# An attention loop rebuilt: four units in flight in place of three, transposes by DMA in place of TensorE

## Chip, cores and metric

One core of one Trainium2 chip. The metric is the time of one launch in microseconds, the median of several runs of the same program. The profile shows one execution of its own.

## What is computed

64 images of 36 patches and 64 texts of 128 tokens make sequences of 164 rows, 192 wide. Two attention layers and an MLP work on them. The first attention normalises queries and keys by head and all 64 sequences pass it; the second has two variants of weights, for the first 32 sequences and for the last. Cut to what matters:

```python
h = concat([tokens(x, W), txt], axis=1)                   # (64, 164, 192)
# attention A, on the layer norm of h; 12 heads of 16
q, k, v = heads(ln(ln(h)) @ W_qkv + b_qkv)
q, k = ln(q) * qn_g + qn_b, ln(k) * kn_g + kn_b
h = h + softmax(q @ k.T * 0.25) @ v @ W_proj + b_proj
# attention L (sequences 0..31) and S (32..63)
nl = ln(ln(h)) * g + b
a = softmax(q @ k.T * 0.25) @ v @ w_proj + b_proj         # no norm of the heads
x = ln(h) + a
out = h + x + gelu(ln(x) @ w_fc1 + b_fc1) @ w_fc2 + b_fc2 # S: a weighted sum of three widths
```

## The kernel before

**Tiling.** Two sequences make a pair of three chunks of 128 rows: chunks 0 and 1 hold the 128 text tokens of either, chunk 2 the 36 patches of both, at rows 0 and 64. A *unit* is one pair in one attention layer: 64 units, 0 to 31 of kind A, 32 to 47 of kind L, 48 to 63 of kind S. After them a second loop does the MLP for 32 pairs.

**Precision.** A float32 operand is split in a float16 "high" part and a float16 rest ("low"), both laid side by side, so that one matmul over 128 rows adds up the products. For a head the 64 columns of `qs` or `ks` hold the high part, the rest and the shift (the negated maximum of its row of scores, itself in two parts). Each of these tiles must be turned, so that the 64 or 128 columns lie on the partitions: `xs` into `xt`, `ks` into `kT`, `qs` into `qT`, after the maxima `qs` once more into `qT`, and `os_` into `ou`.

**Steps.** All engines walk the same function `step(n, ...)`, each with its own list written out by hand (L377 on SyncE, L502 on GpSimd, L700 on ScalarE, L1062 on VectorE, L1434 on TensorE); `run_steps` (L246) rolls equal pairs of steps into a hardware loop. An engine executes its list in order and waits on semaphores. In step n three units are under way: unit n gets its scores, exponentials and the product with v (PV); unit n-1 is normalised (`o_transposes`, `o_norm`) and projected (`proj`, `adds`); unit n+1 gets q, k and v (`qk_product`, `v_product`, head norm) and its transposes; of unit n+2 x is loaded, normalised (`x_stats`, `x_norm`) and turned.

**Scores twice.** A unit's scores are 12 tiles, tile t = 4 c + g of chunk c and three heads. `max_scores` (queries on the partitions, line L1342) lets VectorE take the row maxima (`maxes`, L1027). `shift` (L1031) writes them into `qs`, TensorE turns `qs` again, and `exp_scores` (keys on the partitions, L1342 too) gives the shifted scores, whose exponentials ScalarE writes to `probs` (`exps`, L678). A text tile (t up to 7) is three matmuls, an image tile (t of 8 to 11) six.

**Transposes.** All of them are matmuls against an identity, into the banks `TP`: `transposes_rows` (L1235, 9 matmuls) and `transposes_heads` (L1245, 24 matmuls), with the copies out of PSUM behind them: L1015 and L1020 on VectorE, L668 and L605 on ScalarE.

**Banks.** `SM` (0, 1) takes the scores for the maxima and then PV, `SE` (2, 3) the scores for the exponentials, then the normalisation and the projection, `TP` (4, 5) the transposes, `G0` and `G1` (6, 7) q, k, v. So `max_scores` of a unit waits for the copy of PV of the unit before (L1352), and `exp_scores` for its sum with the residual (L1359).

## Time and profile before

| what | value |
|---|---|
| median of 3 runs | 2505.75 us |
| lowest and highest | 2501.44 and 2534.77 us |
| the profiled execution, its own time | 2539.27 us |
| its span | 2537.5 us |
| mean granted TensorE clock | 0.916 |

The span goes from the first to the last instruction of the profiled execution; 1.8 us lie around it. Attention takes it up to some 2043 us, the MLP loop the rest. Durations below come from this execution, which is 1.3% longer than the median of the runs.

### The profile page before, as it was taken

What the parts mean: (1) busy time and instruction counts of PE and PEld (TensorE: products, weight loads), DVE (VectorE), ACT (ScalarE), POOL (GpSimd) and SP (SyncE); (2) the same over time, 40 slices, a digit from 0 to 9 for tenths busy, and PEclk for the clock granted to TensorE, in tenths of its full rate; (3) what the DMA queues carried; (4) which work ended last, traced back from release to release, by engine and by line L of the source; (5) the groups of instructions that cost most, each with busy time, mean ns of one, the idle gap of its engine ahead of it and who ended that gap; (6) DMA issues with size and microseconds to landing.
All of it is one profiled execution on the core that took longest, in us unless ns stands there. A gap on an engine that the chain in (4) does not pass through costs nothing.

```text
span 2537.5 us, 70748 instructions
## 1 busy us (share of the span) xinstructions
PE 2192.8 (86%) x26960; PEld 1501.9 (59%) x26960; DVE 1789.6 (71%) x4023; ACT 1454.4 (57%) x2786; POOL 802.2 (32%) x828
## 2 busy tenths in 40 slices
PE   4498988888888888989999999999999858788888
PEld 3255555555555555556666666666666546667777
DVE  5767677767777777776676676676676446679998
ACT  0356666656666665666556556556556434457777
POOL 1222222222222222222222222222222145566775
PEclk9889898979889888899999999999999778999999
DMA  2000000000000000000000000000000012221110
GB/s 88 5 15 20 19 19 19 19 19 19 19 19 19 19 19 19 14 21 24 20 23 23 19 22 26 21 20 28 19 19 23 11 49 60 60 61 49 40 44 29
DMA packets 56574, 68.36 MB, mean 27 GB/s; under 512 B 6688, under 2 KB 43552, under 8 KB 56352
## 3 DMA queue, kind: packets, MB, share of 16 engines
q1 hardware_dynamic: 56480, 67.05, 8.3%
q8 instruction: 65, 1.06, 0.2%
q14 instruction: 29, 0.24, 0.0%
HBM read 40.09 MB, written 26.94 MB: 26 GB/s over the span
## 4 chain that ended last, share of the span: by engine, by line
PE 62%; issue 12%; ACT 10%; DVE 9%; POOL 5%; DMA 1%; ACTq 0%; DVEq 0%; SPq 0%; POOLq 0%
PE bank L1342 16%; PE bank L1232 14%; PE bank L1251 7%; PE bank L1380 5%; PE bank L1398 4%; PE bank L1254 4%; PE bank L1411 4%; ACT probs L678 3%; PE bank L1230 3%; PE bank L1552 2%; DVE negmax L1027 2%; DVE hvar L971 2%; POOL resb L544 2%; ACT sq L632 1%; POOL probs L555 1%
## 5 line engine op out<-in xcount | busy, mean ns | idle before, releaser
L1027 DVE TENSOR_REDUCE negmax<-bank 128x3 f32<-128x492 f32 (+1 forms) x768 | 480.4, 665 | 280.7 <-PE bank L1342 272.7
L678 ACT ACTIVATE probs<-bank 128x492 f32<-128x492 f32 (+1 forms) x768 | 411.0, 591 | 58.8 <-PE bank L1342 56.5
L1342 PE MATMUL bank<-kT,qT 64*128 64x164 f16 (+3 forms) x3072 | 279.3, 247 | 115.5 <-DVE negmax L1027 79.7
L1342 PE MATMUL bank<-qT,kT 64*128 64x164 f16 (+3 forms) x3072 | 307.0, 243 | 64.1 <-ACT probs L678 48.6
L1342 PEld LDWEIGHTS bank<-kT,qT 64*128 64x128 f16 (+3 forms) x3072 | 143.7, 100 | 266.3 <-DVE negmax L1027 139.8
L1342 PEld LDWEIGHTS bank<-qT,kT 64*128 64x128 f16 (+3 forms) x3072 | 157.1, 99 | 211.8 <-ACT probs L678 150.8
L1552 PE MATMUL bank<-w_fc,probs 128*128 128x192 f16 (+5 forms) x3456 | 233.0, 226 | 27.9 <-DVE outb L1150 13.5
L1552 PEld LDWEIGHTS bank<-w_fc,probs 128*128 128x128 f16 (+1 forms) x3456 | 217.2, 105 | 45.9 <-POOL probs L555 13.7
L770 ACT ACTIVATE gT<-bank,b_fc 128x328 f32<-128x328 f32 x384 | 184.5, 537 | 99.2 <-PE bank L1531 80.8
L489 POOL TENSOR_TENSOR os_<-on,os_ 128x192 f16<-128x192 f32 x64 | 35.1, 548 | 651.1 <-ACT os_ L698 651.1
L613 ACT ACTIVATE qk<-bank 128x384 f32<-128x384 f32 x192 | 94.4, 492 | 200.7 <-PE bank L1232 200.7
L689 ACT ACTIVATE oT<-bank 128x384 f32<-128x384 f32 x128 | 63.2, 494 | 219.1 <-PE bank L1398 219.1
L1015 DVE COPY qT<-bank 128x984 f16<-128x984 f16 x128 | 85.9, 671 | 134.7 <-PE bank L1254 133.3
L458 POOL TENSOR_TENSOR rstd<-ve,neghalf 128x6 f32<-128x6 f32 x64 | 92.9, 1452 | 256.7 <-DVE ve L932 256.7
L1380 PE MATMUL bank<-probs,v 128*32 128x164 f32 x3072 | 169.8, 325 | 0.0
L668 ACT ACTIVATE qT<-bank 128x984 f16<-128x984 f16 x64 | 63.4, 991 | 185.3 <-PE bank L1254 185.3
L1251 PE MATMUL bank<-idh,qs 128*128 128x128 f16 x1536 | 155.2, 248 | 4.1 <-DVE kT L1020 2.7
L1232 PE MATMUL bank<-w_qkv_A,xt 128*128 128x384 f16 (+1 forms) x960 | 156.3, 299 | 0.0
L1159 DVE TENSOR_TENSOR probs<-gT,probs 128x328 f16<-128x328 f32 x128 | 102.2, 798 | 66.4 <-ACT probs L780 64.6
L605 ACT ACTIVATE ou<-bank 128x768 f16<-128x768 f16 (+1 forms) x128 | 76.3, 648 | 106.6 <-PE bank L1241 106.6
L555 POOL TENSOR_TENSOR probs<-gT,probs 128x328 f16<-128x328 f32 x128 | 116.0, 913 | 47.2 <-ACT probs L780 47.1
L1251 PEld LDWEIGHTS bank<-idh,qs 128*128 128x128 f16 x1536 | 112.1, 113 | 21.6 <-issue 4.6
(220 smaller groups left out, 4548.4 us busy)
## 6 DMA issues: line engine op xcount, KB each, us to landing
h_scratch<-outb SPq DMA_DIRECT2D x32, 288.0 KB, 2.1
hin<-h_scratch SPq DMA_DIRECT2D x32, 288.0 KB, 2.8
x_scratch<-outb SPq DMA_DIRECT2D x32, 288.0 KB, 2.1
hin<-in_txt SPq DMA_DIRECT2D x32, 192.0 KB, 2.4
x2in<-x_scratch SPq DMA_DIRECT2D x32, 192.0 KB
h1in<-h_scratch SPq DMA_DIRECT2D x32, 192.0 KB
out<-outb SPq DMA_DIRECT2D x32, 192.0 KB
patches<-in_patches SPq DMA_DIRECT2D x32, 100.0 KB, 2.2
```

The source lines that it names most:

```text
L555: nc.gpsimd.tensor_tensor(gL[b][:, 1, :], gF[i % 2][:, 1, :], gH[b][:, 1, :], ALU.subtract).then_inc(m_lp, 1)
L678: nc.scalar.activation(probs[0:rows, c, heads_of(g), :], SE[t % 2][0:rows, 0:HG * SEQ].rearrange("p (h s) -> p h s", h=HG), ACT.Exp).then_ ...
L770: nc.scalar.activation(gF[i % 2][:, j, :], bank[j][:, 0:TOK], ACT.Gelu, bias=b_fc1[:, row, t:t + 1], scale=1.0 / WS).then_inc(m_g, 1)
L1027: V.tensor_reduce(out=negmax[0:rows, c, heads_of(g)], in_=SM[t % 2][0:rows, 0:HG * SEQ].rearrange("p (h s) -> p h s", h=HG), op=ALU.max, a ...
L1159: V.tensor_tensor(gL[b][:, 0, :], gF[i % 2][:, 0, :], gH[b][:, 0, :], ALU.subtract).then_inc(m_ld, 1)
L1232: last = mm(out, lhs[:, t, :], w[:, slot, cols], start=i == 0 and bias is None, stop=i == 4)
L1251: tr(half(TP[b])[:, t * SEQ:t * SEQ + TXT], src[:, H * b + 2 * t:H * b + 2 * t + 2, :].rearrange("p a k -> p (a k)"), idh[:, :])
L1254: last = tr(half(TP[b])[:, t * SEQ + TXT:(t + 1) * SEQ], src[r:r + IMG, 2 * H + 2 * t:2 * H + 2 * t + 2, :] .rearrange("p a k -> p (a k)") ...
L1342: last = mm(bank_of[t % 2][q:q + m, cols], lhs[r:r + BLK, h // 2, o:o + m], rhs[r:r + BLK, h // 2, SEQ * b:SEQ * (b + 1)], start=True, sto ...
L1380: mm(SM[b][q:q + 32, g * SEQ:(g + 1) * SEQ], v1[u][:, b, h, :], probs[:, b, h, :], start=g == 0, stop=False, tile_position=(0, q), skip_gr ...
L1398: last = mm(SM[b][q:q + 32, g * SEQ:(g + 1) * SEQ], v1[u][r:r + IMG, 2, h, :], probs[r:r + IMG, 2, h, :], start=False, stop=g == 2, tile_p ...
L1552: last = mm(yacc[c][0:r, 0:ch], g[b][:, j, c * P:c * P + r], w[:, slot, t, :], start=i == 0 and j == 0 and g is gH and slot == 0, stop=i = ...
```

## The change

**Transposes by DMA.** `transposes_rows`, `transposes_heads` and all their copies out of PSUM are gone from the attention loop. SyncE issues a `dma_start_transpose` from SBUF to SBUF in their place: `turn_rows` (one DMA, 128 x 1152 float16) and `turn_heads` (one of 128 x 1536 and two of 48 x 768). `released` waits for a semaphore before each. All stand in SyncE's one queue: in step n the shifted q of unit n, k of n+1, o of n-1, q of n+1, x of n+2.

**Four units in flight.** `max_scores` runs a step early: step n holds the exponentials of unit n, the maxima of n+1, `qk_product` of n+2, `v_product` of n+1 and the projection of n-1. `qs`, `negmax`, `mv`, `ve` and `rstd` get two buffers each. The projection moves in among the exponentials, and PV's image rows (`pv_images`) to the end of the step.

**Banks.** PV accumulates in `TP`, which also takes the normalisation and the tokens; the projection goes to `SM`; `SE` holds only scores for exponentials. Score semaphores are one for each bank. `max_scores` for n+1 waits for `adds` of n-1.

**Moved work.** The addition of `shifts` goes from VectorE to GpSimd (`head_shift`), and the three residual norms of kinds L and S too (`residual_norm`). The table for Ln and Exp is loaded once. `prepare_fc2` moves ahead of the loop. The MLP loop is the same; its inputs now lie in buffers that attention has used.

```diff
-        O_BANK = (SE[0], SE[1], SE[0])
-        Y_BANK = ((SE[1], 0), (SE[1], D), (SE[0], 0))
+        O_BANK = (TP[0], TP[1], TP[0])
+        Y_BANK = ((SM[0], 0), (SM[0], D), (SM[1], 0))
...
+            def turn_heads(src, dst, s_done):
+                sp.dma_start_transpose(dst[:, :, :, 0:TXT].rearrange("p b t n -> p (b t) n"),
+                                       src[:, 0:2 * H, :].rearrange("p g k -> p (g k)")).then_inc(s_done, 16)
+                for b in range(2):
+                    r = IMG_AT[b]
+                    sp.dma_start_transpose(dst[:, b, :, TXT:RUN],
+                                           src[r:r + IMG_PAD, 2 * H:3 * H, :].rearrange("p g k -> p (g k)"))\
+                        .then_inc(s_done, 16)
...
+            def turn_shifted_q(n):
+
+                released(s_ml, at(n, 1, 1))
+                turn_heads(qs[par(n)], qT[par(n)], s_qs[par(n)])
...
+            def head_shift(n, k):
+
+                if k != "A":
+                    return
+                pool.wait_ge(s_qkn, at(n, 1, 1))
+                nc.gpsimd.tensor_tensor(qk[:, :, :, :], qk[:, :, :, :],
+                                        shifts[:, :, :].unsqueeze(2).to_broadcast([P, 2, C, D]),
+                                        ALU.add).then_inc(s_qkb, 1)
...
+            nc.scalar.preload_act_table_set("natural_log_exp_and_others")
...
+            def step(n, K):
+                if K[-1]:
+                    o_transposes(plus(n, -1), 0)
+                    o_transposes(plus(n, -1), 1)
+                if K[1]:
+                    v_product(plus(n, 1), K[1], (0, 1))
+                if K[2]:
+                    tok(plus(n, 2), K[2])
+                if K[-1]:
+                    o_transposes(plus(n, -1), 2)
+                if K[0]:
+                    exp_scores(plus(n, 0), (1,))
+                    exp_scores(plus(n, 0), (0,))
+                if K[1]:
+                    v_product(plus(n, 1), K[1], (2,))
+                if K[0]:
+                    exp_scores(plus(n, 0), (2, 3, 4, 5))
+                    pv_text(plus(n, 0), 0, None)
+                    exp_scores(plus(n, 0), (6,))
+                if K[-1]:
+                    proj(plus(n, -1), K[-1], K[0], K[1], (0, 1))
...
+                if K[1]:
+                    max_scores(plus(n, 1), (0, 1))
...
+                if K[2]:
+                    qk_product(plus(n, 2), K[2], 2)
+                if K[1]:
+                    max_scores(plus(n, 1), (9,))
+                    max_scores(plus(n, 1), (8,))
+                if K[0]:
+                    exp_scores(plus(n, 0), (11,))
+                    pv_text(plus(n, 0), 1, K[2])
+                if K[1]:
+                    max_scores(plus(n, 1), (11,))
+                    max_scores(plus(n, 1), (10,))
+                if K[0]:
+                    pv_images(plus(n, 0))
```

SyncE's queue in two steps near the change from L to S before: a load and a store in each.

```order
L368 DMA hin0<-h1_scratch 128x576
L372 REGISTER_ALU
L374 ISA
L374 DMA x2_scratch<-outb1 128x576
L359 REGISTER_ALU
L368 ISA
L368 DMA hin1<-h1_scratch 128x576
L372 REGISTER_ALU
L374 ISA
L374 DMA x2_scratch<-outb0 128x576
```

After, a step of kind L written out behind the change of kind: the load, then `qT1<-qs1` the shifted q of unit n, `kT0` and `qT0` k and q of n+1, `ou` the output of n-1, `xt` x of n+2, and the store.

```order
L382 DMA hin1<-h1_scratch 128x576
L397 DMA_TRANSPOSE qT1<-qs1 128x12x128
L401 DMA_TRANSPOSE qT1<-qs1 128x6x48 x2
L397 DMA_TRANSPOSE kT0<-ks 128x12x128
L401 DMA_TRANSPOSE kT0<-ks 128x6x48 x2
L393 DMA_TRANSPOSE ou<-os_ 128x9x128
L397 DMA_TRANSPOSE qT0<-qs0 128x12x128
L401 DMA_TRANSPOSE qT0<-qs0 128x6x48 x2
L393 DMA_TRANSPOSE xt<-xa 128x9x128
L389 DMA x2_scratch<-outb0 128x576
```

A step's queue has grown from two entries to thirteen. The plain q of unit n+1 stands behind o of n-1, k and the shifted q.

On TensorE, from the end of the maxima into the exponentials of an L step before (`w_prj_L` is the projection of n-1, `idh,qs` the transposes of the shifted q of unit n, `w_qkv_L` the v product, `qT,kT` the scores for the exponentials):

```order
L1232 MATMUL bank<-w_prj_L,ou 128x192 x15
L1364 ISA
L1251 MATMUL bank<-idh,qs 128x128 x6
L1254 MATMUL bank<-idh,qs 128x36 x6
L1251 MATMUL bank<-idh,qs 128x128 x6
L1254 MATMUL bank<-idh,qs 128x36 x6
L1293 REGISTER_ALU
L1230 MATMUL bank<-b_row_L,both_rows 128x192
L1232 MATMUL bank<-w_qkv_L,xt 128x192 x5
L1230 MATMUL bank<-b_row_L,both_rows 128x192
L1232 MATMUL bank<-w_qkv_L,xt 128x192 x5
L1342 MATMUL bank<-qT,kT 128x164 x12
```

After, from the first exponential tiles to the first image tile (`qT,kT` scores for exponentials of unit n, `kT,qT` scores for the maxima of n+1):

```order
L1364 MATMUL bank<-qT,kT 128x164 x12
L1409 REGISTER_ALU
L1395 MATMUL bank<-probs,v_1 32x164 x12
L1364 MATMUL bank<-qT,kT 128x164 x3
L1442 REGISTER_ALU
L1445 REGISTER_ALU
L1312 MATMUL bank<-w_prj_L,ou 128x192 x10
L1364 MATMUL bank<-qT,kT 128x164 x3
L1312 MATMUL bank<-w_prj_L,ou 128x192 x5
L1372 REGISTER_ALU
L1379 REGISTER_ALU
L1364 MATMUL bank<-kT,qT 128x164 x6
```

The identity matmuls are gone, the projection stands between exponential tiles 6 and 7, and the maxima of the next unit follow in the same step.

On VectorE, around the last maxima of an A step before (`hvar` and `newton` belong to the head norm of unit n+1, `negmax` to unit n, L1059 is `adds` of n-1, L1015 a copy of turned heads):

```order
L1027 TENSOR_REDUCE negmax<-bank 100x3
L1035 CAST qs<-negmax 128x36
L1036 REGISTER_ALU
L1037 TENSOR_TENSOR qs<-negmax,qs 128x36
L1055 ISA
L1058 ISA
L1059 SCALAR_TENSOR_TENSOR outb<-bank,resb 128x192 x3
L1014 REGISTER_ALU
L1015 COPY qT<-bank 128x6x164
L982 SCALAR_TENSOR_TENSOR newton<-hrstd 128x72
L984 REGISTER_ALU
L985 TENSOR_TENSOR newton<-newton,hvar 128x72
```

After (`hvar`, `newton` and `qk` belong to unit n+2, `negmax` and `qs` to n+1):

```order
L1057 TENSOR_REDUCE hvar<-sq 128x72
L1064 TENSOR_SCALAR hve<-hvar 128x72
L1107 REGISTER_ALU
L1108 TENSOR_REDUCE negmax<-bank 100x3
L1071 SCALAR_TENSOR_TENSOR newton<-hrstd 128x72
L1074 REGISTER_ALU
L1075 TENSOR_TENSOR newton<-newton,hve 128x72
L1076 REGISTER_ALU
L1077 SCALAR_TENSOR_TENSOR hrstd<-newton,hrstd 128x72
L1086 TENSOR_TENSOR qk<-qk,hrstd 128x1152
L1108 TENSOR_REDUCE negmax<-bank 100x3
L1118 CAST qs<-negmax 128x36
```

The refinement and the product of the head norm, which came behind the shift, now stand between the last two maxima and ahead of the shift.

## Rows read from the trace of the kernel before

**Rows 1.** The page: busy time, and the chain that ended last, by engine

```profile
PE 2192.8 (86%) x26960; PEld 1501.9 (59%) x26960; DVE 1789.6 (71%) x4023; ACT 1454.4 (57%) x2786; POOL 802.2 (32%) x828
...
PE 62%; issue 12%; ACT 10%; DVE 9%; POOL 5%; DMA 1%; ACTq 0%; DVEq 0%; SPq 0%; POOLq 0%
```

**Rows 2.** SyncE's queue in order of time: first and last store of stage A

```profile
161.19 0.36 SPq L374 DMA_DIRECT2D h_scratch<-outb  x1
...
1166.36 0.34 SPq L374 DMA_DIRECT2D h_scratch<-outb  x1
```

**Rows 3.** Line L374, stores of stages L and S: first and last start

```profile
L374 SPq DMA_DIRECT2D x_scratch<-outb x32: 333/350/357, 1193.2 to 2043.1; - x32
```

**Rows 4.** Windows: two A steps, one L step; the first row names the columns

```profile
core 0: us, PE busy (x) PEld busy (x) DVE busy (x) ACT busy (x) POOL busy (x), PEclk, DMA share, GB/s
913.20:975.60 62.40, 54.92 (x699) 36.33 (x698) 47.03 (x98) 40.45 (x72) 17.81 (x16) 0.94 0.06 19
...
1466.70:1494.20 27.50, 25.56 (x340) 16.96 (x338) 18.78 (x45) 15.91 (x30) 6.26 (x7) 0.94 0.06 21
```

**Rows 5.** Timeline of TensorE in one L step: start, length, group

```profile
1468.43 0.40 PE L1342 MATMUL bank<-qT,kT 64*128 64x164 f16 x6
...
1475.15 0.49 PE L1380 MATMUL bank<-probs,v 128*32 128x164 f32 x8
...
1475.57 1.10 PE L1342 MATMUL bank<-qT,kT 64*100 64x164 f16 x12
...
1484.42 0.33 PE L1230 MATMUL bank<-b_row_L,both_rows 128*128 128x384 f16 x1
...
1485.49 0.48 PE L1342 MATMUL bank<-kT,qT 64*128 64x164 f16 x6
```

**Rows 6.** The same timeline: the transposes of the keys' heads, and what follows them

```profile
1472.88 0.51 PE L1251 MATMUL bank<-idh,ks 128*128 128x128 f16 x6
...
1474.32 0.90 PE L1342 MATMUL bank<-qT,kT 64*36 64x164 f16 x11
```

**Rows 7.** Windows around the projection of an L step, columns as in rows 4

```profile
1491.10:1493.40 2.30, 2.30 (x16) 2.19 (x16) 1.76 (x6) 0.92 (x1) 0.00 (x0) 0.50 0.00 0
```

**Rows 8.** The chain of an A step: the square of q and k, the next maximum

```profile
904.47 1.17 ACT sq L632
...
908.30 0.67 DVE negmax L1027
```

**Rows 9.** Timeline of VectorE, an A step: the refinement and the head norm

```profile
914.18 0.50 DVE L982 SCALAR_TENSOR_TENSOR newton<-hrstd 128x72 f32<-128x72 f32 x1
...
915.25 1.36 DVE L992 TENSOR_TENSOR qk<-qk,hrstd 128x1152 f32<-128x1152 f32 x1
```

**Rows 10.** Timeline of VectorE, an L step: the last two maxima and the shift

```profile
1490.46 1.40 DVE L1027 TENSOR_REDUCE negmax<-bank 100x3 f32<-100x492 f32 x2 [0.45 <-PE bank L1342]
...
1492.18 0.32 DVE L1037 TENSOR_TENSOR qs<-negmax,qs 128x36 f16<-128x36 f32 x1
```

**Rows 11.** Timeline, an A step: from the keys' high part to q's low part

```profile
918.10 1.20 ACT L653 ACTIVATE ks<-qk 128x1152 f16<-128x1152 f32 x1
...
922.31 0.76 DVE L1007 SCALAR_TENSOR_TENSOR qs<-qk,qs 128x576 f16<-128x576 f32 x1
```

**Rows 12.** Groups of instructions, costliest first

```profile
L1027 DVE TENSOR_REDUCE negmax<-bank 128x3 f32<-128x492 f32 (+1 forms) x768 | 480.4, 665 | 280.7 <-PE bank L1342 272.7
L678 ACT ACTIVATE probs<-bank 128x492 f32<-128x492 f32 (+1 forms) x768 | 411.0, 591 | 58.8 <-PE bank L1342 56.5
...
L483 POOL TENSOR_TENSOR qk<-qk,gains 128x1152 f32<-128x1152 f32 x32 | 83.7, 2616 | 38.4 <-ACT sq L632 38.4
```

**Rows 13.** DMA issues: size and median time from issue to landing

```profile
probs<-in_attn_W_qkv SPq DMA_DIRECT2D x1, 576.0 KB, 4.2
probs<-in_ffn_w_qkv SPq DMA_DIRECT2D x1, 576.0 KB, 6.4
...
columns<-in_columns SPq DMA_DIRECT2D x1, 14.5 KB, 1.8
```

More of the change, by code:

```diff
@@ L39 @@
 TILES = C * NHG
+IMG_PAD = 48
+RUN = TXT + IMG_PAD
+AHEAD, BEHIND = 2, 1
+PROJ_AT, PROJ_LAG, TOK_LEAD = 0, 2, 3
 WS = 64.0
@@ L244, in kind, with kinds_at @@
             return "A" if n < PAIRS else "L" if n < PAIRS + LARGE else "S"
+        def kinds_at(n):
+            return {i: kind(n + i) for i in range(-BEHIND, AHEAD + 1)}
         def run_steps(eng, step):
-            n = -2
-            while n <= UNITS:
-                kinds = [kind(n + i) for i in (-1, 0, 1, 2)]
+            n = -AHEAD
+            while n < UNITS + BEHIND:
+                K = kinds_at(n)
                 end = n
-                while [kind(end + i) for i in (-1, 0, 1, 2)] == kinds:
+                while end < UNITS + BEHIND and kinds_at(end) == K:
                     end += 1
                 pairs = (end - n) // 2
-                if n < 2 or n % 2 or pairs < 2:
-                    step(n, n % 2, *kinds)
+                if n < BEHIND + 2 or n % 2 or pairs < 2:
+                    step(n, K)
                     n += 1
@@ L1105, in _ @@
+            prepare_fc2()
             dve.wait_ge(s_zero, 1)
@@ new lines, in exp_scores, with text_heads @@
+            def exp_scores(n, tiles):
+                u = par(n)
+                for t in tiles:
+                    if t < 2:
+                        pe.wait_ge(s_qs[u], at_parity(n, 48))
+                    if t >= 2 or later(n, 1):
+                        pe.wait_ge(s_ex[t % 2], at(n, TILES // 2, t // 2))
+                    score_tile(n, t, SE, kT[u], qT[u]).then_inc(s_st[t % 2], 1)
+            def text_heads(u, b, heads):
+                for h in heads:
+                    g, q = h // 4, 32 * (h % 4)
+                    last = mm(TP[b][q:q + 32, g * SEQ:(g + 1) * SEQ], v1[u][:, b, h, :], probs[:, b, h, :],
+                              start=g == 0, stop=False, tile_position=(0, q), skip_group_check=True)
+                return last
```

807 lines of the change are left out of this document (381 added, 426 removed).

## The prediction

> **What bounds the kernel now.** I read the page first. TensorE is busy for 86% of the span and carries 62% of the chain that ended last, ahead of 12% "issue", 10% ScalarE and 9% VectorE [rows 1]. An average says little here, so next comes the length of a step, from SyncE's stores: kind A goes from 161.19 to 1166.36 us in 31 steps, 32.4 us each, and kinds L and S from 1193.2 to 2043.1 in 31 steps, 27.4 each [rows 2, 3]. The loop is 1880 us of the execution's 2539.27, and only it changes. Then the windows: in an L step of 27.5 us TensorE is busy for 25.6, VectorE 18.8, ScalarE 15.9; in two A steps of 62.4 us TensorE 54.9, VectorE 47.0, ScalarE 40.5 [rows 4]. So L is close to bound by TensorE. A has 3.7 us a step in which TensorE stands, and the chain shows where: from the square of q and k to the next maximum 3.8 us pass on ScalarE and VectorE, with no TensorE among them [rows 8].
>
> **What goes.** One `transposes_heads` of 24 matmuls takes 1.44 us (1472.88 to 1474.32) [rows 6]. A step has three, and 18 matmuls of `transposes_rows`, by proportion 1.08 us. TensorE loses 5.4 us and keeps 20.2 in L and 22.1 in A. Five copies leave VectorE and five ScalarE, with the shift addition and the table loads in A; neither engine was the bound in rows 4, so I count nothing for them by themselves. If TensorE were the only limit, the step would be 20 to 22 us. It will not be, because a ring of waits replaces the copies.
>
> **What comes: SyncE's queue.** I count the ring from the moment when the shift of unit n is written to `qs`. SyncE then turns the shifted q of n, k of n+1, o of n-1 and q of n+1, in this order, and only then may the maxima of n+1 begin. The trace of before has no DMA that transposes, so the price is bounded by rows. A `turn_heads` moves 384 + 2 x 72 = 528 KB, a `turn_rows` 288 KB. 14.5 KB land in 1.8 us, 576 KB in 4.2 [rows 13]: 4.3 ns a KB over a fixed 1.8 us. That makes 2.3 us in the queue for a `turn_heads` and 1.2 for a `turn_rows`, and 1.8 more to land. From below the DMA costs only its issue, 0.35 us [rows 2], three times: 1.05 us. From above, the 576 KB that landed in 6.4 us behind others [rows 13] give 4.6 us over the fixed part, 4.2 for 528 KB. I take 2.3, the row that had its queue nearly to itself, and keep 1.05 and 4.2 for the range. Three heads and one rows, 8.1, and 1.8 to land make 9.9 us. The queue also waits: k and q need high and low parts first, which before took from 918.10 to 923.07, 5.0 us [rows 11]; after, the keys' high part starts about 1.2 us behind the shift, on either kind: in A the addition now on GpSimd (2.6 us by the product of the same shape, L483 [rows 12]) begins 1.3 us before the shift is done, in L PV's copies come first. So q can be turned from 6.2 us on, and o, whose path through ScalarE and GpSimd ends at about the same time, stands before it. I add 1.4 us for this: **11.3 us** from shift to the first maximum. The other way round the ring is shorter: shifted q lands after 2.3 + 1.8 = 4.1 us, then exponential tiles 0 to 5 at 0.59 us [rows 12] and a v copy, about 4.1, then projection and sum, 1.5: 9.7 us.
>
> The Trainium skill's page DMA: Bandwidth & Descriptors, section Latency and other measured facts, gives transposing DMAs an effective 261 GB/s; by that a `turn_heads` would take 2.1 us and a step be some 0.6 us shorter, 40 us in all. No row of before can show it.
>
> **From the first maximum to the end of `qk_product`.** TensorE runs 8 text tiles for maxima (0.40 us a pair), 3 image tiles (1.10 a pair) and three chunks of q and k (1.07 each, 1484.42 to 1485.49) [rows 5]: 1.6 + 1.65 + 3.2 = 6.45 us. VectorE's eight maxima of 0.67 us [rows 12] fit beside it. With waits **7.0 us**.
>
> **From there to the next shift.** L: TensorE has five more image tiles and eight PV heads (0.49) [rows 5], 3.2 us. Tiles 11 and 10 come last, so both maxima (0.67 each) follow, then the shift (1491.86 to 1492.50, 0.64) [rows 10]: 5.2, with waits **5.5 us**. A: copy and square come first, 0.6 us to the start of the square; from it to the next maximum 3.8 us as before [rows 8]; then a maximum 0.67, the refinement 1.07 and the product 1.36 (914.18, 915.25) [rows 9], the last maximum 0.67 and the shift 0.64: **8.8 us**. Here the change hurts itself: the head norm of n+2 now stands ahead of the shift of n+1 on VectorE, and behind that shift wait SyncE's whole queue and all exponentials.
>
> **The sum.** L: 11.3 + 7.0 + 5.5 = 23.8 us. A: 11.3 + 7.0 + 8.8 = 27.1 us. A ring added from pieces is always too short: small waits between engines, and a clock that falls when TensorE stands. I add 6%: 25.2 and 28.7. Against 27.4 and 32.4 that saves 2.2 x 31 = 68 and 3.7 x 31 = 115 us, 185 with the step between. PV's image rows at the end of the step and the o transposes lie in TensorE's wait for the shifted q and cost nothing while it lasts; without that cover they are some 3 us. The residual norms on GpSimd (three small operations in L) are hidden by its idle time, 21 of 27.5 us [rows 4]; they would cost about 1.5. `prepare_fc2` ahead of the loop may cost some us once. 2539.3 - 185 = 2354 us in the profiled execution's own time. This stands 1.3% above the median of the runs, so the forecast is 2354 / 1.0134 = 2323, rounded **2325 us**.
>
> **Rivals.**
> *Slow transposes (slower).* The mechanism is the queue of SyncE, at the wait for the plain q of n+1. With 4.2 us for a heads transpose and 2.3 for a rows transpose the link is 3 x 4.2 + 2.3 + 1.8 = 16.7 us. L becomes 29.2 and A 32.5, with the 6% 31.0 and 34.5: +59 to +177 us, 2564 to 2680, middle 2620. It decides from where the saved time is gone: 1.06 x (link + 12.5) = 27.4 gives a link of 13.3 us in L, a heads transpose of 3.3 us; in A 3.7. For it speaks that thirteen DMAs a step replace two and none of this kind was seen; against it that the DMA engines are only 6% busy in both windows [rows 4].
> *Better overlap (faster still).* Without the 6% the steps are 23.8 and 27.1, 276 us saved, 2233; with the low price the turn of q starts at 6.2 and the link is 9.1 us, 21.6 and 24.9, 412 saved, 2099. Between them 2200. For it: TensorE keeps only 20 to 22 us of work. Against: the ring has hardly any slack in A.
> *The clock takes it back (about the same).* In the projection of an L step the granted clock is 0.50, the lower level, 1.2 GHz, though TensorE is busy for all of that window [rows 7]. After the change TensorE stands for some 3 us a step, waiting for the shifted q. If a quarter of its 9.7 us on the ring runs at the lower level, a step is 2.4 us longer: 27.6 and 31.1, 34 us saved, 2472. Against: the slack ends in the exponentials, where ScalarE sets the pace and a slow TensorE costs little.
> *Transposes block by block.* 16.5 blocks of 128 x 128 in a `turn_heads`, 9 in a `turn_rows`: if each paid the 1.8 us of a small DMA [rows 13] in turn, a step would spend 67.5 x 1.8 = 122 us in the queue, 64 steps 7.8 ms, some 8400 us in all. No row speaks for it but that none excludes it. The Trainium skill's page VectorE: DVE Perf Modes, section The three transpose paths, gives 1309 ns for one 128 x 128 block by DMA against 390 ns on TensorE; were that paid for every block, a step's queue would be 88 us, and the kernel 6300 us.
>
> **Chances.** Forecast 0.50, better overlap 0.17, slow transposes 0.17, the clock 0.13, block by block 0.03. A measurement of this kernel can tell about 2% from no change, so within 2% is 2456 to 2556. Faster: the forecast, the better overlap and a third of the clock case, less a little of the forecast's tail, 0.70. Slower: the slow transposes and the blocks, 0.20. The same: 0.10. The range goes from the better overlap, 2180, to just above the middle of the slow transposes, 2640; the forecast's own is 2240 to 2430.
>
> **What would show it.** Stores 28 to 29 us apart in A and 25 in L. About 5.4 us less busy TensorE a step. The landing of a `turn_heads`' first DMA near 3.5 us, and TensorE's longest wait at the first exponential tile, released by `qT`, not by `negmax`. The first tile for the maxima waits for `qT` too. Wrong would be: a heads transpose above 3.3 us; a step bound by TensorE with no wait for a DMA; a granted clock well under 0.9 with stores as far apart as before; or a change in the MLP loop's 490 us.

## The result and the profile after

The changed kernel takes 2846.56 us (median of 4 runs, 2827.51 to 2848.56); beside it the kernel before took 2517.82 us (4 runs, 2501.44 to 2534.77). The ratio is 1.129, with a 95% interval of 1.118 to 1.139: slower, where 2325 us were forecast, and above the end of the forecast's range, 2640. The profiled execution of after is one of 2848.56 us, with a span of 2846.7 and a mean granted clock of 0.725 (0.916 before).

The page of after, its busy times, the granted clock in 40 slices, the DMA packets and queue, and the chain that ended last, to be held against [rows 1]:

```profile
PE 2218.8 (78%) x21200; PEld 1384.0 (49%) x21200; DVE 1620.7 (57%) x3575; ACT 1201.2 (42%) x2402; POOL 987.8 (35%) x954
...
PEclk9866666666666666666776667666677667989999
...
DMA packets 632057, 209.89 MB, mean 74 GB/s; under 512 B 582176, under 2 KB 619040, under 8 KB 631840
...
q1 hardware_dynamic: 631968, 208.70, 35.9%
...
PE 40%; SPq 20%; DVE 15%; issue 11%; DMA 8%; POOL 5%; ACT 2%; DVEq 0%; POOLq 0%; ACTq 0%
```

TensorE has 5760 matmuls fewer and is busy 26 us longer. SyncE's queue, which had 0% of the chain, has 20%, and the DMAs, which had 1%, have 8. The clock row stands at 6 and 7 through the attention loop and at 9 in the MLP loop.

SyncE's timeline, the stores: the first and the last of kind A, then the first and the last of L and S.

```profile
197.39 0.56 SPq L389 DMA_DIRECT2D h_scratch<-outb  x1
1348.88 0.58 SPq L389 DMA_DIRECT2D h_scratch<-outb  x1
1379.87 0.60 SPq L389 DMA_DIRECT2D x_scratch<-outb  x1
2356.65 0.34 SPq L389 DMA_DIRECT2D x_scratch<-outb  x1
```

A step of A takes 37.1 us (32.4 before), one of L or S 31.5 (27.4) [rows 2, 3]. The span is 309.2 us longer, and the stores share that out: 36.2 us before the first store, 146.3 in the 31 A steps, 4.2 between the kinds, 126.9 in the 31 steps of L and S, and 4.4 less behind the last store. So nearly all of it is the step, and the MLP loop has no part in it.

The windows of one step of A and of most of one of L (to be read with [rows 4]):

```profile
1042.46:1080.03 37.57, 29.25 (x256) 16.98 (x256) 21.86 (x44) 15.23 (x30) 11.56 (x9) 0.64 0.38 75
1590.00:1621.25 31.25, 25.95 (x248) 14.46 (x245) 15.06 (x36) 11.84 (x22) 9.33 (x10) 0.67 0.45 89
```

The L window leaves out the first 1.3 us of its step. The whole step, from one turn of the shifted q to the next (1588.69 to 1621.25), is 32.56 us, one of the longer ones; TensorE is busy in it for 26.87 us, with 72 transposes of heads and 18 of rows gone, at a mean clock of 0.69: what it saves in instructions it gives back in clock. VectorE and ScalarE are half idle. No compute engine is the bound over the whole step. The DMA engines moved 89 GB/s at a share of 0.45. That is where SyncE's queue comes in. Its timeline in that L step, from the written shift on:

```profile
1588.69 1.46 SPq L397 DMA_TRANSPOSE qT<-qs  x1
1590.21 2.84 SPq L401 DMA_TRANSPOSE qT<-qs  x2
1593.47 1.43 SPq L397 DMA_TRANSPOSE kT<-ks  x1
1594.95 2.87 SPq L401 DMA_TRANSPOSE kT<-ks  x2
1598.09 1.28 SPq L393 DMA_TRANSPOSE ou<-os_  x1
1599.69 1.27 SPq L397 DMA_TRANSPOSE qT<-qs  x1
1601.02 3.02 SPq L401 DMA_TRANSPOSE qT<-qs  x2
1604.36 1.30 SPq L393 DMA_TRANSPOSE xt<-xa  x1
```

The queue is full for 17 us of the step, with gaps of 0.4 us at most, and the eleven transposing DMAs hold it for 1.3 to 1.5 us each (the pairs of 48 x 768 on the average of their two), the one of 128 x 1536 and the one of 48 x 768 alike. TensorE's timeline of the same step, where it waits, and the three chunks of q and k:

```profile
1594.33 0.62 PE L1364 MATMUL bank<-qT,kT 64*128 64x164 f16 x6 [2.85 <-DMA qT<-qs]
...
1601.11 1.78 PE L1312 MATMUL bank<-w_prj_L,ou 128*128 128x192 f16 x10 [0.51 <-DMA ou<-os_]
...
1605.40 0.66 PE L1364 MATMUL bank<-kT,qT 64*128 64x164 f16 x5 [1.07 <-DVE outb L1144]
1609.65 1.81 PE L1312 MATMUL bank<-w_qkv_L,xt 128*128 128x384 f16 x5
1612.20 1.81 PE L1312 MATMUL bank<-w_qkv_L,xt 128*128 128x384 f16 x5
1614.77 1.13 PE L1312 MATMUL bank<-w_qkv_L,xt 128*128 128x384 f16 x5
```

From these two views come the three pieces of the ring in L: link 1588.69 to 1605.40, 16.7 us; middle to 1615.9, 10.5; tail to the next turn of the shifted q at 1621.25, 5.3. The profile puts the wait of the first tile for the maxima down to the sum of the projection (`outb`), which itself waited for `ou` from the queue. But that sum ended at 1604.72, 0.68 us before the tile. The last DMA of the plain q was issued at 1602.8 and landed 2.4 us later, at 1605.2:

```profile
L401 SPq DMA_TRANSPOSE qT<-qs x2: 1252/1489/1726, 1601.0 to 1602.8; - x2
...
DMA to landing us min/median/max: 2.4/2.7/3.0
```

In the A step it is the same: the sum ends at 1058.43, q's last DMA lands at about 1058.9, the tile starts at 1059.05. So by these times the plain q comes last, and the projection half a us ahead of it. In A the pieces are 16.7 us (1042.4 to 1059.05), 10.5 and 10.3. A chunk of q and k takes 1.81 us where it took 0.98 at the upper clock.

The tail of A has something of its own. VectorE's and GpSimd's timelines of A at the shift:

```profile
1076.70 0.67 DVE L1108 TENSOR_REDUCE negmax<-bank 100x3 f32<-100x492 f32 x1
1077.47 2.11 DVE L1118 CAST qs<-negmax 128x36 f16<-128x36 f32 x1
1079.62 0.32 DVE L1120 TENSOR_TENSOR qs<-negmax,qs 128x36 f16<-128x36 f32 x1
```

```profile
1076.86 2.62 POOL L582 TENSOR_TENSOR qk<-qk,shifts 128x1152 f32<-128x1152 f32 x1 [2.78 <-DVE qk L1086]
```

The cast writes 36 elements a partition and takes 2.11 us while GpSimd's addition of `shifts` runs; its 64 instances took 16.1 us before and take 73.9 now.

### The profile page after: what moved, and what is told of

Read it like the earlier page. It is cut to its first block, busy times and chain, and to the rows that moved or that the text cites. A ratio compares the mean times of both kernels' runs of the same rounds, so it can differ in the third digit from the quotient of the medians.

```text
span 2846.7 us, 59859 instructions
## 1 busy us (share of the span) xinstructions
PE 2218.8 (78%) x21200; PEld 1384.0 (49%) x21200; DVE 1620.7 (57%) x3575; ACT 1201.2 (42%) x2402; POOL 987.8 (35%) x954
## 4 chain that ended last, share of the span: by engine, by line
PE 40%; SPq 20%; DVE 15%; issue 11%; DMA 8%; POOL 5%; ACT 2%; DVEq 0%; POOLq 0%; ACTq 0%
PE bank L1364 16%; PE bank L1312 15%; SPq L401 13%; DMA ou<-os_ 7%; SPq L397 6%; DVE negmax L1108 4%; PE bank L1310 3%; DVE qs L1118 3%; PE bank L1572 2%; POOL resb L654 2%; DVE qk L1086 2%; DVE hvar L1057 1%; POOL probs L665 1%; PE bank L1551 1%; PE bank L1395 1%
## 5 line engine op out<-in xcount | busy, mean ns | idle before, releaser
L1364 PE MATMUL bank<-qT,kT 64*128 64x164 f16 (+3 forms) x3072 | 448.9, 315 | 215.5 <-DMA qT<-qs 184.9
L1364 PE MATMUL bank<-kT,qT 64*128 64x164 f16 (+3 forms) x3072 | 378.2, 283 | 90.1 <-issue 38.5
L1364 PEld LDWEIGHTS bank<-qT,kT 64*128 64x128 f16 (+3 forms) x3072 | 219.0, 121 | 402.0 <-issue 172.4
L1144 DVE SCALAR_TENSOR_TENSOR outb<-bank,resb 128x192 f32<-128x192 f32 x192 | 62.7, 354 | 411.0 <-PE bank L1312 410.6
L1312 PE MATMUL bank<-w_qkv_A,xt 128*128 128x384 f16 (+1 forms) x960 | 247.1, 419 | 0.0
L573 POOL TENSOR_TENSOR qk<-qk,gains 128x1152 f32<-128x1152 f32 x32 | 84.4, 2638 | 370.0 <-ACT sq L734 370.0
L1312 PEld LDWEIGHTS bank<-w_qkv_A,xt 128*128 128x128 f16 x960 | 134.6, 141 | 65.5 <-issue 55.2
L1436 PE MATMUL bank<-idf,oT 128*128 128x128 f32 x576 | 121.1, 337 | 53.0 <-ACT oT L798 50.8
L550 POOL TENSOR_SCALAR resb<-hin,mv,rstd 128x192 f32<-128x192 f32 x96 | 96.0, 1011 | 141.6 <-issue 92.1
L1395 PEld LDWEIGHTS bank<-probs,v 128*32 128x32 f32 x3072 | 100.3, 137 | 54.8 <-issue 17.3
```

Source lines behind the costliest of these rows:

```text
L1312: last = mm(out, lhs[:, t, :], w[:, slot, cols], start=i == 0 and bias is None, stop=i == 4)
L1364: last = mm(bank_of[t % 2][q:q + m, cols], lhs[r:r + BLK, o:o + m], rhs[r:r + BLK, b, h // 2, 0:SEQ], start=True, stop=True)
L1395: last = mm(TP[b][q:q + 32, g * SEQ:(g + 1) * SEQ], v1[u][:, b, h, :], probs[:, b, h, :], start=g == 0, stop=False, tile_position=(0, q), ...
L1436: last = tr(O_BANK[c][:, g * P:(g + 1) * P], oT[:, g, c, :], idf[:, :])
```

## The experiments

Twelve kernels. The first four ran on one chip (before: 2548.02 us, one run), the next four together (2528.01, 13 runs), then two (2530.43, 17 runs) and two (2533.18, 11 runs). Step lengths are always (last minus first store) / 31 of the profiled execution: A, and L with S. Where no number of runs is given there was one. "Less" and "more" are against the 2846.56 us of the changed kernel, which was not run again beside them; the kernel before, which was, moved by 30 us from one group of runs to the next, so a difference of that size shows nothing by itself, and the step lengths carry the argument. The kernels without the image-row DMAs and those with all or two of the heads transposes on TensorE also clear `qT` and `kT` once at the start, on GpSimd, which puts their first step 7.2 us later (94.9 in place of 87.7 us).

**What a transposing DMA costs.** A kernel of its own with SyncE alone: eight transposes of each size back to back, then four of each with a wait for landing between; nothing of the reference is computed.

```diff
+SIZES = ((16, 128), (48, 768), (48, 1536), (128, 128), (128, 768), (128, 1152), (128, 1536), (128, 2304))
+                for i in range(TOGETHER):
+                    sp.dma_start_transpose(d[:, i, :, :], src[0:r, 0:c]).then_inc(s, 16)
+                sp.wait_ge(s, 16 * TOGETHER)
```

> A kernel of its own that computes nothing and only issues transposing DMAs from SBUF to SBUF on SyncE's queue: 16x128, 48x768, 48x1536, 128x128, 128x768, 128x1152, 128x1536, 128x2304 (rows x columns, float16), first eight of each size back to back, then four of each that wait for their own landing. 'Price per DMA': all sizes up to 128x1536 are 1.2 to 1.5 us apart. 'Price per byte' (the prediction's 4.3 ns a KB): 0.1 us for 16x128, 0.3 for 48x768, 1.7 for 128x1536, 2.5 for 128x2304.

Measured: the group of that line in one window for each size, 128 x 128, 128 x 1536 and 128 x 2304 of the second part (duration min/median/max in ns):

```profile
L37 SPq DMA_TRANSPOSE dst128x<-src x4: 1095/1101/1120, 159.7 to 166.6; - x4
...
L37 SPq DMA_TRANSPOSE dst128x<-src x4: 1274/1360/1430, 189.8 to 200.4; - x4
...
L37 SPq DMA_TRANSPOSE dst128x<-src x5: 1439/2679/2695, 204.0 to 221.4; - x5
```

One block costs the queue 1.10 us, twelve blocks 1.36, eighteen 2.68 (the last window holds one of the size before, its 1439); 16 x 128 costs 1.09 and 48 x 768 1.19. Landing takes 2.2 us for the smallest and 4.5 for the largest. Back to back it is much the same up to 9 blocks (1.23 for 128 x 128, 1.38 for 128 x 1152) and 1.75 for 128 x 1536. So up to about nine blocks the price is one for each instruction and hardly one for its bytes: `turn_heads` with three instructions costs three such prices, 4.35 us in after's trace.

**The six image-row DMAs left out.** Both 48 x 768 DMAs of every `turn_heads` go; the image columns of `qT` and `kT` stay zero.

```diff
-                for b in range(2):
-                    r = IMG_AT[b]
-                    sp.dma_start_transpose(dst[:, b, :, TXT:RUN],
-                                           src[r:r + IMG_PAD, 2 * H:3 * H, :].rearrange("p g k -> p (g k)"))\
-                        .then_inc(s_done, 16)
```

> The changed kernel without the two small transposing DMAs of every turn_heads: the image columns of q and k stay zero, 5 of 11 transposing DMAs are left in a step, and 396 of 540 tiles of 16 x 128. Theory 'price per DMA': each holds SyncE's queue for 1.3 to 1.4 us whatever its size, so a turn_heads takes 1.4 in place of 4.4 us, the link from shift to first maximum falls from 16.7 to 8 or 9 us, and a step is 6 to 8 us shorter: 2350 to 2450 us in all. Theory 'price per byte': the queue loses 27% of its time, 4 us a step, about 2650. Rival 'the clock alone': the link shrinks, but TensorE's pieces remain long at a granted clock of 0.65, and less than 3 us a step is gained.

Measured: 2410.9 us, 436 less; A 30.6, L and S 24.2, 6.6 and 7.3 us a step less. The time is that of the price per DMA. (By bytes the DMAs left out are 108 of 540 blocks, 20% and not 27, which takes the other theory still farther off.) Six DMAs of 1.44 are 8.6 us of queue. But not all of the 7.3 came off the queue directly. TensorE's timeline in a step at the change from L to S shows the middle:

```profile
1530.14 0.53 PE L1361 MATMUL bank<-kT,qT 64*128 64x164 f16 x4 [0.24 <-issue]
...
1533.03 0.98 PE L1309 MATMUL bank<-w_qkv_S,xt 128*128 128x384 f16 x5
...
1536.74 1.10 PE L1361 MATMUL bank<-kT,qT 64*100 64x164 f16 x12
```

The shift was done at 1517.08, so the link is 13.1 us, 3.6 less than in after, and the middle 6.6, 3.9 less. A chunk of q and k takes 0.98 us again, its time at the upper clock: the granted clock is 0.50 from 1524 to 1530 and 1.00 from 1531 to 1536. In this step that was half of the gain. Over the whole run the mean of these matmuls in L and S falls from 450 and 439 ns to 340; in A from 481 to 358, where some steps still have the middle at 0.50.

The link did not fall to the 8 or 9 us expected: in this step and the five behind it, it is 11.5 to 14 us. The queue is no longer full there. Here the turn of o waits for `os_`, which GpSimd ends at 1522.84, and the plain q stands behind it and is issued at 1524.53, 7.5 us behind the shift. Its landing comes on top: 5.5 us here, at 1530.0, right ahead of the tile, and 3.7 by the median of the run. From 1524 to 1530 the share of the DMA engines is 1.01.

**One more small DMA a step.** Of the keys' image rows into a buffer that nobody reads.

```diff
                 turn_heads(ks, kT[par(n)], s_kt[par(n)])
+                sp.dma_start_transpose(spare[:, :, :], ks[IMG_AT[0]:IMG_AT[0] + IMG_PAD, 2 * H:3 * H, :]
+                                       .rearrange("p g k -> p (g k)")).then_inc(s_kt[par(n)], 16)
```

> The changed kernel with one more transposing DMA of 48x768 a step, of the keys' image rows into a buffer that nobody reads, between the keys' and o's in SyncE's queue; the next write of the keys waits for it too. Theory (the queue is the ring in every step): 1.45 us more a step, 64 steps, 93 us: 2940 us, stores 38.5 apart in A and 32.9 in L and S. Rival (the ring runs through the landing or through the compute engines, and the queue has slack behind the keys): under 30 us more.

Measured: 2909.37 us, 63 more; A 37.7 (+0.6), L and S 32.6 (+1.1). The queue is on the path in both, in L and S with three quarters of a DMA's price and in A with two fifths. The full 93 us of the theory did not come; the rival's 30 was passed. Why A pays less was not looked into.

**Filler matmuls ahead of the first exponential tile.** 28 of 128 x 128, whose results nobody reads, in TensorE's wait for the shifted q.

```diff
+                    filler(plus(n, 0), 28)
                     exp_scores(plus(n, 0), (1,))
```

> The changed kernel with 28 more matmuls of 128 x 128 on TensorE in every step, whose result nobody reads, just ahead of the first exponential tile, where TensorE waits for the shifted q (3 us at a granted clock of 0.64). Theory 'clock': the work keeps the granted clock up, a chunk of q and k takes 1.1 to 1.3 us in place of 2.56, the middle part of the ring falls from 10.5 to 7.5 us, and the whole to 2650 to 2700 us, though TensorE does more. Rival 'queue alone': the clock may rise, but the step stays at 37.5 and 31.4 us, or grows by what the filler exceeds the wait.

Measured: 2848.63 us, no change; A 36.95, L and S 31.5. Windows of an A step: the exponentials, the projection, and from the first maximum to the end of the second chunk of q and k (after the span of the window the busy times of PE, PEld, DVE, ACT and POOL, then the granted clock, the DMA share and GB/s). First the changed kernel:

```profile
1048.00:1054.50 6.50, 5.89 (x51) 3.38 (x51) 1.57 (x4) 4.11 (x8) 2.81 (x4) 0.50 0.69 129
1054.50:1059.00 4.50, 3.21 (x18) 2.18 (x18) 0.98 (x3) 1.16 (x2) 0.82 (x2) 0.50 0.71 120
1059.00:1069.50 10.50, 10.45 (x60) 4.78 (x60) 5.18 (x8) 2.84 (x6) 1.00 (x1) 0.53 0.32 85
```

Then with the filler, the same places:

```profile
1041.50:1048.00 6.50, 4.79 (x51) 2.69 (x51) 1.65 (x4) 4.58 (x9) 3.30 (x4) 0.76 0.70 129
1048.00:1052.50 4.50, 3.21 (x18) 2.18 (x18) 0.98 (x3) 0.58 (x1) 0.35 (x1) 0.50 0.71 120
1052.50:1063.00 10.50, 10.42 (x60) 4.76 (x60) 5.18 (x8) 2.83 (x6) 1.04 (x1) 0.53 0.33 85
```

In the changed kernel the clock falls in the wait for the shifted q (1044.50 to 1048.00: TensorE busy for 0.34 us, mean clock 0.58). The filler lifted the clock of the exponentials from 0.50 to 0.76, and the projection then only waited longer for `ou` (1.14 us instead of 0.34). But the clock fell again within that window: it is 0.94 from 1044.0 to 1045.6 and 0.50 from 1045.8 on, ahead of the wait for `ou`, which ends at 1048.37. It stays there through the middle, which is as long as it was. So the run shows that a faster clock among the exponentials buys nothing while the queue sets the link. The clock of the middle it did not reach, and so did not test.

**The head addition back on VectorE**, behind the shift of the unit ahead.

```diff
-                    head_shift(plus(n, 1), K[1])
...
                     shift(plus(n, 1))
+                if K[2]:
+                    head_shift(plus(n, 2), K[2])
```

> The changed kernel with the addition of the shifts (head_shift) back on VectorE, behind the shift of the maxima. Theory 'port': in an A step GpSimd's addition (2.62 us) runs beside VectorE's cast of the maxima, which takes 2.11 us there and 0.26 in an L step; without it the shift is written 1.85 us earlier, the queue of SyncE starts that much earlier, and an A step falls from 37.5 to about 35.7 us; L stays at 31.4. The whole: about 2790 us. Rival 'the length of the cast is a wait that something else sets': A stays at 37.5 and the whole within 10 us of 2847.

Measured: 2760.68 us, 86 less; A 34.5 (-2.7), L and S 31.4. The cast's 64 instances are back at 16.0 us:

```profile
L1116 DVE CAST qs<-negmax 128x36 f16<-128x36 f32 x64 | 16.0, 250 | 6.6
```

The theory holds, and A fell by more than its 1.85. 58 us of the 86 are the cast itself; the rest was not taken apart.

**The head norm behind the shift**, the addition still on GpSimd. The edit is VectorE's order alone, but the addition waits for the head norm and so moves behind the shift too.

```diff
-                if K[2]:
-                    head_refine(plus(n, 2), K[2])
-                    head_norm(plus(n, 2), K[2])
                 if K[1]:
                     maxes(plus(n, 1), (11,))
                     shift(plus(n, 1))
+                if K[2]:
+                    head_refine(plus(n, 2), K[2])
+                    head_norm(plus(n, 2), K[2])
```

> The changed kernel with all its DMAs, and only VectorE's order in kind A changed: the refinement and the product of the head norm of n+2 stand behind the shift of n+1. Theory (in the ring of the changed kernel every microsecond ahead of the shift counts): the shift comes 2.05 us sooner after the second-last maximum, and the slow cast of 2.1 us no longer meets GpSimd's addition, another 1.8; the keys are then final some 2 us later than SyncE's queue wants them, which gives that much back. Net 1.5 to 2.5 us an A step: 34.6 to 35.6 apart, 2770 to 2800 us. Rival (the queue alone sets A's step, as TensorE's filler suggested): A still 36.5 or more, 2825 us or more.

Measured: 2766.58 us (2 runs), ratio to before 1.094 (1.086 to 1.102); A 34.55 (-2.6), L and S unchanged; the cast is at 253 ns. The time lies a little past the theory's far end. But this run takes two costs away at once, and the run before, which kept the head norm ahead of the shift and only freed the cast, gained as much in A (2.7 us). So in the ring of the changed kernel nothing is seen to be won by the order itself beyond the collision; the last two runs below measure the order apart.

**The shifted q back on TensorE.**

```diff
-                if K[0]:
-                    turn_shifted_q(plus(n, 0))
...
                     o_transposes(plus(n, -1), 1)
+                if K[0]:
+                    shift_transposes(plus(n, 0))
```

> The changed kernel with one of the three heads transposes of a step, that of the shifted q, back on TensorE: 24 matmuls into the two PSUM banks of the exponential scores, one copy on VectorE and one on ScalarE; k, q and the rows keep their DMAs. Theory (SyncE's queue is the ring, each transposing DMA holds it 1.3 to 1.45 us): three DMAs, 4.35 us, leave the queue ahead of the keys. The keys' low part is ready some 3 us behind the shift in an L step and 2 us in an A step, so 1.7 and 2.6 us a step are won and not 4.35: stores about 29.8 us apart in L and S and 34.5 in A, some 2715 us. Rival (TensorE's path, where 24 matmuls of 1.4 us come back, is as long as the queue's): no gain, 2850 us.

Measured: 2738.71 us, 108 less; A 35.3 (-1.9), L and S 29.9 (-1.6). L as worked out: 4.35 us leave the queue, but the keys' DMA starts only 3.0 us behind the shift (1607.65 to 1610.65 in one step). A gained less than its 2.6, and why is open.

**All heads on TensorE**, rows by DMA, the rebuilt order kept.

```diff
+                if K[1]:
+                    k_transposes(plus(n, 1))
...
+                if K[1]:
+                    q_transposes(plus(n, 1))
```

> The changed kernel with all three heads transposes of a step back on TensorE (72 matmuls, three copies on VectorE and three on ScalarE a step); only the two rows transposes stay DMAs, and the rebuilt order of the loop stays. Theory (the loss is the DMA transposes alone): TensorE is busy some 24.5 us a step in L at the upper clock, the link from the shift to the next maximum is gone, stores 27 us apart in L and S and 31 to 32 in A: 2480 to 2540 us, as before the change or a little under. Rival (the rebuilt order itself loses, with PV's image rows late and the head norm ahead of the shift): stores 29 or more apart in L, 34 in A, 2620 us or more.

Measured: 2609.08 us, 237 less; L and S 27.4, as before the change; A 33.3, above the expected 31 to 32. The page's clock row:

```profile
PEclk9868888888888888889999998888989879989999
```

L decides for the theory. For A neither had it right, and the whole missed the theory's 2540 by 69 us: what was left is the cast, as the next run shows.

**All heads on TensorE and the addition on VectorE**: two edits shown above, together.

```diff
+                    k_transposes(plus(n, 1))
...
+                    q_transposes(plus(n, 1))
...
-                    head_shift(plus(n, 1), K[1])
...
                     shift(plus(n, 1))
+                if K[2]:
+                    head_shift(plus(n, 2), K[2])
```

> As e6_all_heads_on_tensor, and the head-norm addition of kind A taken from GpSimd to VectorE, behind the shift of the unit ahead of it, as in e1_head_shift_on_dve. Theory: the port cost found in e1 (2.6 us an A step, of which the ring through SyncE was part) does not need the DMA ring: 1 to 2 us less an A step than e6, 30 to 60 us less in all, which puts it under the kernel before. Rival: without the queue the shift is no longer on the longest path and the addition only takes VectorE's time: no gain over e6 within 15 us.

Measured: 2523.48 us (10 runs), ratio to before 0.9965 (0.992 to 1.001); A 30.6, 2.7 less than in the run above, L and S 27.15. The gain, 86 us, is larger than the 30 to 60 expected and as large as it was with all the DMAs: the collision costs A 2.7 us a step in either ring. With these two edits out, the whole loss is gone, and nothing that could be told is won.

**The keys alone by DMA**, on top of the last one.

```diff
-                    k_transposes(plus(n, 1))
...
+                if K[1]:
+                    turn_k(plus(n, 1))
```

> As e10_all_on_tensor_shift_on_dve, with one heads transpose of a step, that of the keys, put back on SyncE's DMAs; q and the shifted q stay on TensorE. Theory (a transposing DMA costs only where its queue is on the path; e10's step is bound by TensorE): the keys' DMAs start some 3 us behind the shift, take 4.35 and land 2.7 later, 10 us in all, while the first tile for the maxima comes 14 us behind the shift in e10's L step (1600.1 to 1614.1). So 24 matmuls, 1.2 to 1.4 us a step, leave TensorE's path and nothing takes their place: 64 steps, 60 to 90 us less than e10, 2430 to 2465 us, a ratio to before of 0.965 to 0.975. Rival (the rows of o behind the keys in the queue now come late for the projection, or the clock gives the gain back): 2500 or more, ratio 0.99 or above.

Measured: 2526.5 us (12 runs), ratio 1.000 (0.997 to 1.003); A 31.4, L and S 27.0. The theory falls. The keys' DMAs are hidden as said, but TensorE's time did not fall. Windows of 1500 to 1900 us, first without and then with the keys' DMAs:

```profile
1500.00:1900.00 400.00, 352.09 (x4638) 230.94 (x4639) 235.03 (x573) 221.32 (x403) 136.35 (x147) 0.92 0.19 44
```

```profile
1500.00:1900.00 400.00, 351.46 (x4378) 226.21 (x4378) 238.65 (x572) 212.23 (x393) 133.63 (x143) 0.88 0.29 63
```

260 matmuls fewer in 400 us, the same busy time: 351.5 instead of 352.1. The granted clock went from 0.92 to 0.88. TensorE's waits only changed places: those for the exponentials went from 4.0 to 16.5 us, those for `xt` from 14.0 to 3.9 and those for q's low part from 15.7 to 11.9; all of them together are 47.3 and 46.5. So in L the second half of the rival, the clock gives it back, is what fits; its first half doesn't, since waits for `ou` are 0.4 us in all. In A (600 to 1000 us) it is otherwise: the busy time does fall, from 358.5 to 336.6, at a clock of 0.83 and 0.82, but the waits grow by as much, those for the exponentials from nothing to 14.5 us.

**The same with the head norm behind the shift.** The edit is the one of VectorE's order above.

> As e11_keys_by_dma, and in kind A the refinement and the product of the head norm of n+2 stand behind the shift of n+1 on VectorE instead of ahead of it. Theory of the prediction (the head norm ahead of the shift lengthens A by its 2 us, because exponentials and transposes hang on the shift): A 1 to 2 us a step shorter than in e11, 30 to 60 us less, L unchanged. Rival (with TensorE as the bound, its o transposes and PV fill that time, and the keys' high part only starts later): within 10 us of e11.

Measured: 2479.77 us (6 runs), ratio to before 0.980 (0.976 to 0.984): the fastest of those that compute the reference, but its interval lies on both sides of the 2% from which a change counts, so it stays open whether it is one. A 29.95 (-1.4), L and S 27.3, 0.2 more, though the edit does not touch them.

**All heads on TensorE, with the head norm behind the shift.**

> As e10_all_on_tensor_shift_on_dve (no heads transpose by DMA), with the refinement and the product of the head norm of kind A behind the shift on VectorE, as in e12_norm_behind_shift. Theory (the 1.4 us an A step that e12 won over e11 come from VectorE's order alone and not from the keys' DMAs): A 29.2 us a step against 30.6 in e10, L as in e10, some 45 us less: 2475 to 2485 us, ratio to before 0.975 to 0.985. Rival (without the keys' DMAs TensorE is the bound in A too, and an earlier shift helps it little): within 15 us of e10, ratio 0.99 to 1.00.

Measured: 2498.93 us (6 runs), ratio 0.988 (0.983 to 0.993); A 30.1, L and S 27.5. 25 us less than without that edit, between the theory's 45 and the rival's 15. VectorE's order is worth 0.5 us an A step here and 1.4 beside the keys' DMAs. L and S, which have no head norm, came out 0.35 us longer, so the 0.5 is little more than what two executions differ by. That the two edits help each other is what the ratios suggest (0.009 less here, 0.020 there); why was not taken apart. The new banks, the residual norms on GpSimd and the later `pv_images` stayed as changed in every run and were not tried one by one.

## Why the prediction was wrong

**The price of a transposing DMA** was the step that failed first. The forecast took 2.3 us of queue for a `turn_heads`, from rows of contiguous transfers by their bytes [rows 13], and bounded it by 4.2. It is 4.35, just above that bound. The size alone was not the error: the price was put on bytes, and it belongs to the instruction. Three instructions at 1.3 to 1.5 us each make it, and the microbenchmark has 1.10 us for a single block and 1.36 for twelve. The rows transpose was put at 1.2 and measured 1.28, right because it is one instruction. By the Trainium skill's page DMA: Bandwidth & Descriptors, section Latency and other measured facts, a `turn_heads` would take an estimated 2.1 us at 261 GB/s. The trace does not agree: 528 KB in 4.35 us are 124 GB/s, and the largest transpose alone has 220 GB/s (128 x 2304 in 2.68 us). The Trainium skill's page VectorE: DVE Perf Modes, section The three transpose paths, has 1309 ns for one 128 x 128 block; one such block took 1.10 us alone and 1.23 back to back here, and twelve in one DMA 1.36, so it is near the price of one instruction, and not of each block.

**The link**, 11.3 us, became 16.7 in L and in A. That is the figure that the rival of the slow transposes gave from its 4.2. Its mechanism, the queue ahead of the plain q, is the one that ran, with the projection half a us ahead of it; with a chance of 0.17 it stood far too low. What should have weighed more is that its break-even, 3.3 us a `turn_heads`, lay well inside its two bounds, 0.9 us below the upper. The rest of the forecast's sum for the link was small too: in the run without the image-row DMAs, with 1.4 us for a heads transpose in place of its 2.3, the link was still 11.5 to 14 us, and in the step shown the way by the exponentials and the projection, put at 9.7 us, took 12.1 (the sum of the projection's first two chunks ended at 1529.22).

**The middle**, 7.0 us, measured 10.5 in both kinds. The count was right: where the clock stayed up it took 6.6 us (image-row DMAs left out). The rest is the clock, which was held to be a rival of its own; the forecast had only its general 6% for it. It put the price into the exponentials, where ScalarE would hide it; the trace has the granted clock of 0.50 past them, in the maxima and `qk_product`, where TensorE is the bound. The slow transposes and the clock were treated as alternatives, and here they came together. That the long waits bring the clock down is read from the run without the image-row DMAs, which changed both; the filler, made to test the clock by itself, did not reach the middle.

**Above the rival too.** The time is 167 us above the upper end of the slow transposes, 2680. About 96 of them are steps (37.1 and 31.5 us against its 34.5 and 31.0), 36 the time until the first store, and the rest the 1.3% that the forecast took off for its profiled execution, which for the changed kernel was no longer than the median. That L came within 0.5 us of the rival's 31.0 is partly luck: the middle was 3.5 us too long, and the 6% on the sum, 1.8 us, stood in for half of it.

**The tail** was right in L, 5.3 against 5.5 us. In A it was 10.3 against 8.8. What was missing is in the shift: its two instructions took 0.64 us [rows 10] and take 2.5 beside GpSimd's addition; the run with the addition back on VectorE measured that at 2.7 us a step. That the head norm ahead of the shift hurts was right only in part: with the collision gone it costs 1.4 and 0.5 us a step where TensorE does most of the transposes, and in the changed kernel's own ring no run shows a cost of its own. The forecast followed that addition only as a delay of the keys.

**TensorE's loss of work** was right in count, and worth nothing: 5.4 us a step of transposes gone, and its busy time in an L step is 26.9 of 32.6 us against 25.6 of 27.5 [rows 4].

**Left out but for a word** were the 36 us until the first store. The forecast said that `prepare_fc2` ahead of the loop may cost some us once. It does: before, it ran behind the first norm, beside other engines' work; after, it stands ahead of it, and the first unit's statistics begin 9.3 us later. Before, then after:

```profile
78.47 0.88 DVE L925 BATCH_NORM_STATS2 stats<-hin 128x6 f32<-128x192 f32 x3
...
87.73 0.88 DVE L1032 BATCH_NORM_STATS2 stats<-hin 128x6 f32<-128x192 f32 x3
```

The other 27 us lie behind that, in the first unit's longer way, with one unit more in flight and the first DMA transposes in it; no run takes them apart. In the profiled execution with both costs removed the first store is 34 us later than before: 9.3 of `prepare_fc2`, 7.2 of the clearing of `qT` and `kT`, and 18 of the longer way. Its steps are some 64 us shorter than before (1.8 in each A step, 0.25 in L and S), so the late start takes back half of them. These two executions lie 30 us apart, though, and the medians only 5: at the medians the steps' gain is an estimated 40 us, and the late start takes back nearly all of it.

Of what was to be seen, the stores were said to be 28 to 29 and 25 us apart and were 37.1 and 31.5; the wait of the first exponential tile for `qT` was right (3.29 us in A, 2.85 in L), and so was that of the first tile for the maxima, by the landing times above; the landing of 3.5 us for a first DMA was right within 0.3 (3.8); the MLP loop is the same. The less busy TensorE did not come. Two of the signs of error that were named came: a price above 3.3 us, and a clock well under 0.9, though with the stores farther apart. One sum does not come out: between 2099 and 2233 the middle is 2166, not 2200; nothing here hangs on it.

## What to carry to other kernels

Count DMAs that transpose by instructions in their queue, and not by bytes, and lay that queue out in full beside the ring that waits for it: eleven of them held SyncE for 15.5 us of a step. Where a change makes TensorE wait in one place, price the clock in the next place where TensorE is the bound; in one step of the run without the image-row DMAs the shorter link and the higher clock behind it each gave half. Small operations on VectorE that the rest of the loop waits for should not stand beside a long two-input operation of GpSimd, nor behind work that nobody waits for yet. Work moved ahead of a loop still delays the loop's start: look for what it ran beside before.

## What the runs showed of the hardware

- A transposing DMA from SBUF to SBUF holds its queue for 1.09 us with 16 x 128 elements, 1.10 with 128 x 128, 1.22 with 128 x 768, 1.36 with 128 x 1536 and 2.68 with 128 x 2304, and lands 2.2 to 4.5 us after its issue, each alone in the queue. In a window with the DMA engines' share at 1.01 one of 128 x 1536 took 5.5 us to land.
- A cast of 128 x 36 elements on VectorE takes 0.25 us, and 2.11 us while GpSimd adds two operands of 128 x 1152 in SBUF. A reduction out of PSUM beside it keeps its 0.67 us.
- 28 filler matmuls in a wait raised the mean granted clock of the exponentials behind it from 0.50 to 0.76. It was at 0.50 again some 4 us after the first exponential tile, ahead of the next long wait.
- With 72 transposes a step on TensorE or with 48 of them, its busy time in 400 us of L and S was the same, 352.1 and 351.5: the granted clock went from 0.92 to 0.88. In A it fell from 358.5 to 336.6, and its waits grew instead.
